# Three softmax batches cut at steps 2 and 8, and a gate made of Tanh and Square instead of Silu

### What is the reference?

```python
# 1. token scorer: the softmax runs over an axis of length one
h      = tanh(x @ W1 + b1); energy = h @ W2 + b2
h      = (x * softmax(squeeze(energy), axis=1)[..., None]).sum(axis=1)
# 2. recurrence over the 16 steps on layernorm(h), 32 blocks of 8x8 per position
k, v, q = x @ W_k.T, x @ W_v.T, x @ W_q.T
k_norm = k_t / (norm(k_t) + 1e-6)
delta  = v_t - einsum('bnij,bnj->bni', S, k_norm)
S_new  = tanh(S + einsum('bni,bnj->bnij', delta, k_norm))
Sq     = einsum('bnij,bnj->bni', S_new, q_t)
out    = Sq * silu(Sq)                       # the gate
h      = h + out
# 3. grouped feed forward: two steps (2048 rows) share one of 8 groups
h      = h + (layernorm(h) @ w1[g].T + b1[g]) @ w2[g].T + b2[g]
```

### What does the change do?

Three parts.

- The batches of softmax, deviations and key norms become steps 0-1, 2-7 and 8-15. The input comes in pieces of 2, 2, 4, 4, 4 steps, and the scorer runs once per piece. The keys ahead of the loop are four steps in two pairs. The small products of the later batches move from GpSimd (with its power function) to ScalarE's Exp and VectorE.
- The gate `read_sum * silu(read_sum)` becomes `(tanh(read_sum / 2) + 1) * half_sq`, with `half_sq = read_sum^2 / 2` from one more activation. Silu is used no longer.
- The roots of batch 1 are taken at the end of turn 0 on ScalarE (turn 1 before), those of batch 2 in turn 3 (turn 4 before). Each such place loads the Sqrt table, takes the roots and loads the Exp table.

```diff
-BATCHES = [(0, 4), (4, 8), (8, 16)]
-CHUNK = 4
-KEYS = [(0, 1), (1, 2), (2, 4), (4, 6), (6, 8), (8, 10), (10, 12), (12, 14), (14, 16)]
-REHEARSALS = 9
-KEYS_MID = {3: [7]}
-KEYS_END = {0: [4], 1: [5], 2: [6], 3: [8]}
-EXP_TURNS = {0: 1, 3: 2}
-WEIGHT_TURNS = {1: 1, 4: 2}
-ROOT_TURNS = {1: 1, 4: 2}
-GAIN_TURNS = {2: 1, 5: 2}
-NORM_TURNS = {2: 3, 5: 4, 7: 5, 9: 6, 11: 7}
+PIECES = [(0, 2), (2, 4), (4, 8), (8, 12), (12, 16)]
+BATCHES = [(0, 2), (2, 8), (8, 16)]
+SCORED = [1, 3, 5]
+KEYS = [(0, 2), (2, 4), (4, 6), (6, 8), (8, 10), (10, 12), (12, 14), (14, 16)]
+REHEARSALS = 6
+SCORE_TURNS = {1: 3, 2: 4}
+KEYS_END = {0: [3, 4], 1: [5], 2: [6, 7]}
+EXP_TURNS = {3: 2}
+ROOT_TURNS = {3: 2}
+GAIN_TURNS = {4: 2}
+NORM_TURNS = {1: 3, 4: 4, 5: 5, 7: 6, 9: 7, 11: 8}
 ...
 # GpSimd: exponential(), weights(), gains() are gone
             for n in range(STEPS):
                 if has(n - 1):
                     query_product(n - 1, 1)
-                if n in WEIGHT_TURNS:
-                    weights(WEIGHT_TURNS[n])
-                if n in GAIN_TURNS:
-                    gains(GAIN_TURNS[n])
+                if n == 1:
+                    unit_key(2)
                 if has(n + 1):
                     retrieve(n + 1, 0)
-                if n > 0 and n in EXP_TURNS:
-                    exponential(EXP_TURNS[n])
 ...
 # TensorE, ahead of the loop and in turn 0
             energies(0)
             turn_weights(1)
             keys(1)
-            keys(2)
             value(0, 0)
             value(0, 1)
             score(1)
-            keys(3)
+            score(2)
             turn_weights(2)
+            keys(2)
 ...
                     energies(1)
+                    energies(2)
                     query(0)
 ...
 # ScalarE, the gate
-                fn(gate_b, read_sum[:, m % 2], ACT.Silu).then_inc(silu_ready, 1)
+                fn(half_sq[:], read_sum[:, m % 2], ACT.Square, scale=math.sqrt(0.5)).then_inc(gate_ready, 1)
+                fn(gate_b, read_sum[:, m % 2], ACT.Tanh, scale=0.5).then_inc(gate_ready, 1)
 ...
 # ScalarE, ahead of the loop
-            load_set(ACT.Sqrt)
+            load_set(ACT.Sqrt, 1)
             deviations1(0)
-            raw_norms(0, 1)
+            raw_norms(0, 2)
+            load_set(ACT.Exp, 2)
             take_squares(1)
-            take_squares(2)
             take_keys(1)
-            take_keys(2)
-            raw_norms(1, 4)
-            load_set(ACT.Silu)
 ...
 # ScalarE, turn 0
                     score_tanh(1)
-                    take_squares(3)
-                    take_keys(3)
                     take_weights(2)
+                    take_energy(1)
+                    score_tanh(2)
                     squash(0, 1)
-                    take_energy(1)
+                    take_energy(2)
+                    take_squares(2)
+                    take_keys(2)
+                    take_exponential(1)
                 if has(n):
                     take_query(n)
 ...
                 if n > 0 and has(n):
                     squash(n, 1)
+                if n in EXP_TURNS:
+                    take_exponential(EXP_TURNS[n])
+                if n == 0:
+                    load_set(ACT.Sqrt, 3)
+                    deviations1(1)
+                    raw_norms(2, 6)
+                    load_set(ACT.Exp, 4)
                 if n in ROOT_TURNS:
+                    load_set(ACT.Sqrt, 5)
                     deviations1(ROOT_TURNS[n])
-                    raw_norms(*BATCHES[ROOT_TURNS[n]])
-                    load_set(ACT.Silu)
+                    raw_norms(6, 16)
+                    load_set(ACT.Exp, 6)
 ...
 # VectorE
             def gated(m):
-                tt(gate_b, read_sum[:, m % 2], gate_b, ALU.mult).then_inc(gated_ready, 1)
+                stt(gate_b, gate_b, 1.0, half_sq[:], ALU.add, ALU.mult).then_inc(gated_ready, 1)
 ...
             first_unit_key()
-            square_sums(1)
-            square_sums(2)
+            norms(1)
+            norm_reciprocals(1)
             for n in range(STEPS):
                 if has(n):
                     outer(n, 0)
                     if n > 0:
                         update(n, 0)
                 if n == 0:
-                    norms(1)
-                    norm_reciprocals(1)
                     centre(2)
+                    square_sums(1)
+                    moments_of(2, 4)
 ...
+                if n == 1:
+                    std_reciprocals(1)
+                    gains(1)
+                    norms(2)
+                    norm_reciprocals(2)
 ...
                 if has(n):
                     outer(n, 1)
 ...
                 if n == 0:
-                    norms(2)
-                    norm_reciprocals(2)
-                if n < CHUNKS - 1:
-                    moments_of((n + 1) * CHUNK, (n + 2) * CHUNK)
+                    moments_of(4, 8)
+                    shift(1)
+                    sum_reciprocals(1)
+                    weights(1)
+                    square_sums(2)
+                if n in (1, 2):
+                    moments_of(*PIECES[n + 2])
```

More of the change, by code:

```diff
@@ L11 @@
+import math
 from contextlib import ExitStack
@@ L34 @@
 WC_RING = 4
-BATCHES = [(0, 4), (4, 8), (8, 16)]
-PARTS = [(0, 1), (1, 2), (2, 4), (4, 8), (8, 10), (10, 12), (12, 14), (14, 16)]
-HEAD_PARTS = 3
-CHUNK = 4
-CHUNKS = STEPS // CHUNK
-KEYS = [(0, 1), (1, 2), (2, 4), (4, 6), (6, 8), (8, 10), (10, 12), (12, 14), (14, 16)]
-HEAD_KEYS = 3
+PIECES = [(0, 2), (2, 4), (4, 8), (8, 12), (12, 16)]
+WIDE = 4
+BATCHES = [(0, 2), (2, 8), (8, 16)]
+SCORED = [1, 3, 5]
+PARTS = [(0, 1), (1, 2), (2, 4), (4, 6), (6, 8), (8, 10), (10, 12), (12, 14), (14, 16)]
+KEYS = [(0, 2), (2, 4), (4, 6), (6, 8), (8, 10), (10, 12), (12, 14), (14, 16)]
+HEAD_KEYS = 2
 PAIR = 2
 SQUARES_RING = 4
-REHEARSALS = 9
-KEYS_MID = {3: [7]}
-KEYS_END = {0: [4], 1: [5], 2: [6], 3: [8]}
-SUM_TURNS = {0: [3], 1: [4], 2: [5], 3: [6, 7], 4: [8]}
-EXP_TURNS = {0: 1, 3: 2}
-WEIGHT_TURNS = {1: 1, 4: 2}
-ROOT_TURNS = {1: 1, 4: 2}
-GAIN_TURNS = {2: 1, 5: 2}
-NORM_TURNS = {2: 3, 5: 4, 7: 5, 9: 6, 11: 7}
+REHEARSALS = 6
+SCORE_TURNS = {1: 3, 2: 4}
+KEYS_END = {0: [3, 4], 1: [5], 2: [6, 7]}
+SUM_TURNS = {0: [], 1: [3, 4], 2: [5], 3: [6, 7]}
+EXP_TURNS = {3: 2}
+ROOT_TURNS = {3: 2}
+GAIN_TURNS = {4: 2}
+NORM_TURNS = {1: 3, 4: 4, 5: 5, 7: 6, 9: 7, 11: 8}
 DEVIATIONS = {m + 3: [m] for m in range(STEPS)}
@@ L65, in batch_of, with piece_of @@
     return next(b for b, (lo, hi) in enumerate(BATCHES) if lo <= step < hi)
+def piece_of(step):
+    return next(c for c, (lo, hi) in enumerate(PIECES) if lo <= step < hi)
 def reciprocals_for(step):
@@ L113, in vit_tower_kernel @@
         proj = {c: sb(f"w{c}", [P, KT, DIM]) for c in "kvq"}
-        th = sb("th", [P, CHUNK * P])
+        th = sb("th", [P, WIDE * P])
         energy = sb("energy", [P, STEPS])
@@ L145, in vit_tower_kernel @@
         read_sum = sb("read_sum", [P, 2, DIM])
+        half_sq = sb("half_sq", [P, DIM])
         h2 = sb("h2", [P, STEPS, DIM])
@@ L162, in vit_tower_kernel @@
         wc = sb("wc", [P, WC_RING, KT, DIM])
-        warm = sb("warm", [P, 1])
+        warm = sb("warm", [P, 8])
         late_raw = sb("late_raw", [P, 2, 6])
@@ L179, in vit_tower_kernel @@
         rows_in = {c: sem(f"w{c}_in") for c in "kvq"}
-        xt_in = [sem(f"xt_in{c}") for c in range(CHUNKS)]
-        x_in = [sem(f"x_in{c}") for c in range(CHUNKS)]
+        xt_in = [sem(f"xt_in{c}") for c in range(len(PIECES))]
+        x_in = [sem(f"x_in{c}") for c in range(len(PIECES))]
         group_in = [sem(f"group_in{i}") for i in range(RING)]
@@ L201, in vit_tower_kernel @@
         qry_taken, read_ready = sem("qry_taken"), sem("read_ready")
-        silu_ready, gated_ready = sem("silu_ready"), sem("gated_ready")
+        gate_ready, gated_ready = sem("gate_ready"), sem("gated_ready")
         h2_ready, nmean2_ok, stat2_ok, ve2_ok = sem("h2_ready"), sem("nmean2_ok"), sem("stat2_ok"), sem("ve2_ok")
@@ L220, in key_bank @@
         def key_bank(i):
-            bank = (mix_b, qry_b, rec_b, mix_b, mix_b, mix_b, mix_b, mix_b, mix_b)[i]
+            bank = rec_b if i == 1 else mix_b
             return bank[:, 0:(KEYS[i][1] - KEYS[i][0]) * DIM]
@@ L237, in score_bank @@
         def score_bank(c):
-            return fold_b if c < 2 else mix_b
+            return (fold_b, qry_b, fold_b, mix_b, mix_b)[c]
         block = ctx.enter_context(nc.Block())
@@ L246, in load_columns @@
             def load_columns(c):
-                lo, hi = c * CHUNK, (c + 1) * CHUNK
+                lo, hi = PIECES[c]
                 sp.dma_start(xt[:, :, lo * P:hi * P], x_cols[:, :, lo * P:hi * P]).then_inc(xt_in[c], 16)
             def load_rows(c):
-                lo, hi = c * CHUNK, (c + 1) * CHUNK
+                lo, hi = PIECES[c]
                 sp.dma_start(x[:, lo:hi], x_rows[:, lo:hi]).then_inc(x_in[c], 16)
@@ L261, in _ @@
             load_rows(0)
+            sp.dma_start(rows["q"][:], w_q).then_inc(rows_in["q"], 16)
             load_columns(1)
```

(92 more changed lines are left out.)

5 lines of the change are left out of this document (2 added, 3 removed).

### What does the profiler show before the change?

The page is one execution under the profiler, slowest core; times in us unless marked ns, Lnnn a source line. Parts: engine busy times, 40 slices in busy tenths (PEclk is TensorE's granted clock), DMA queues, the critical chain, the costliest instruction groups (busy, mean ns, idle before and its releaser), DMA issues.

```text
span 206.3 us, 3184 instructions; the slowest of 8 cores (200.1 to 206.3 us)
## 1 busy us (share of the span) xinstructions
PE 179.1 (87%) x994; PEld 148.7 (72%) x994; DVE 160.2 (78%) x240; ACT 133.3 (65%) x332; POOL 147.6 (72%) x122
## 2 busy tenths in 40 slices
PE   6389799498889699499999999999999999999973
PEld 6339486396678586388787877878787878788852
DVE  2055996986968949498979897989798797979732
ACT  2107765176644768886868767876868677689730
POOL 2000269985577969689899999999999999977400
PEclk9859999889999999979999999999999999999999
DMA  7899998720000190004700750192039000000102
GB/s 140 203 222 358 295 280 293 304 124 3 3 0 2 19 380 11 0 0 158 277 3 0 255 205 3 22 337 100 3 121 332 30 4 25 2 25 6 51 25 76
DMA packets 7015, 24.24 MB, mean 117 GB/s; under 512 B 852, under 2 KB 3030, under 8 KB 4950
## 3 DMA queue, kind: packets, MB, share of 16 engines
q1 hardware_dynamic: 6848, 23.90, 35.6%
q10 hardware_dynamic: 150, 0.13, 0.4%
HBM read 21.93 MB, written 2.10 MB: 116 GB/s over the span
## 4 chain that ended last, share of the span: by engine, by line
PE 56%; ACT 13%; POOL 12%; issue 9%; DMA 5%; DVE 3%; ACTq 0%; POOLq 0%; SPq 0%; DVEq 0%
PE rec_b L409 14%; PE fold_b L568 13%; POOL ret_prod L345 10%; PE mix_b L552 7%; DMA xt<-x_cols 5%; PE qry_b L460 5%; PE del L568 3%; PE del L460 3%; PE mix_b L460 3%; ACT qry L738 2%; PE del L409 2%; ACT state L729 2%; PE fold_b L447 2%; PE fold_b L409 2%; ACT L704 1%
## 5 line engine op out<-in xcount | busy, mean ns | idle before, releaser
L345 POOL TENSOR_TENSOR ret_prod<-state,key 128x1024 f32<-128x1024 f32 x30 | 59.2, 1974 | 17.1 <-ACT state L729 17.0
L356 POOL TENSOR_TENSOR out_prod<-state,qry 128x1024 f32<-128x1024 f32 x32 | 66.8, 2088 | 4.1 <-ACT qry L738 3.1
L974 DVE SCALAR_TENSOR_TENSOR upd<-del,gain_sq,key 128x1024 f32<-128x1024 f32 x32 | 40.9, 1279 | 20.2 <-PE del L409 20.2
L568 PE MATMUL fold_b<-w1g,w2g 128*128 128x257 f32 x224 | 54.7, 388 | 0.0
L568 PEld LDWEIGHTS fold_b<-w1g,w2g 128*128 128x128 f32 x224 | 42.1, 198 | 5.1
L409 PE MATMUL rec_b<-ident,ret_prod 128*128 128x128 f32 x240 | 32.9, 281 | 8.3 <-POOL ret_prod L345 8.2
L992 DVE TENSOR_REDUCE read_sum<-out_prod 128x128 f32<-128x1024 f32 x32 | 38.6, 1208 | 0.0
L409 PEld LDWEIGHTS rec_b<-ident,ret_prod 128*128 128x128 f32 x240 | 27.1, 144 | 15.3 <-POOL ret_prod L345 13.5
L985 DVE TENSOR_TENSOR state<-state,upd 128x1024 f32<-128x1024 f32 x30 | 36.6, 1221 | 1.0
L729 ACT ACTIVATE state<-state 128x1024 f32<-128x1024 f32 x30 | 31.5, 1050 | 0.0
L335 POOL TENSOR_TENSOR key<-key,nrecip 128x256 f32<-128x256 f32 x15 | 11.0, 731 | 22.5 <-DVE nrecip L961 22.5
(11 more groups left out here) (134 smaller groups left out, 254.2 us busy)
## 6 DMA issues: line engine op xcount, KB each, us to landing
w1g<-ffn_w SPq DMA_DIRECT2D x8, 1028.0 KB, 6.0
w2g<-ffn_w SPq DMA_DIRECT2D x8, 1024.0 KB, 8.6
xt<-x_cols SPq DMA_DIRECT2D x4, 512.0 KB, 12.3
x<-x_rows SPq DMA_DIRECT2D x4, 512.0 KB, 12.3
out<-h SPq DMA_DIRECT2D x16, 128.0 KB, 1.7
wk_rows<-w_k SPq DMA_DIRECT2D x1, 256.0 KB, 2.7
wv_rows<-w_v SPq DMA_DIRECT2D x1, 256.0 KB, 10.5
wq_rows<-w_q SPq DMA_DIRECT2D x1, 256.0 KB, 13.6
```

The costliest lines, as they stand in the source:

```text
L345: tt(ret_prod[:, h].rearrange("p (c i) -> p c i", i=BLK), state[:, (n - 1) % 2, h].rearrange("p (c i) -> p c i", i=BLK), key[:, n, h * HKE ...
L356: tt(out_prod[:, h].rearrange("p (n i j) -> p j n i", i=BLK, j=BLK), state[:, n % 2, h].rearrange("p (j n i) -> p j n i", j=BLK, i=BLK), q ...
L568: last = mm(unit_bank(u)[:, 0:DIM + 1], w2g[:, g % RING, o, h * P:(h + 1) * P], w1g[:, g % RING, o, :], start=(o == 0), stop=(o == OT - 1) ...
L974: stt(upd[:].rearrange("p (j c) -> p j c", j=BLK).rearrange("p j (n i) -> p j n i", i=BLK), del_b[h][:, 0:P].rearrange("p (n i) -> p n i", ...
```

### What were the times without the change?

| | |
|---|---|
| median of 3 runs | 210.36 us (208.82 to 210.66) |
| profiled execution, own time | 208.14 us |
| its span, slowest core | 206.3 us (cores 200.1 to 206.3) |
| PE, DVE, ACT, POOL busy | 179.1, 160.2, 133.3, 147.6 us |
| PE busy of 0 to 24, of 24 to 31 us | 17.82, 5.42 us |
| PE busy of 31 to 38, of 38 to 48 us | 5.22, 7.94 us |
| PE busy of 48 to 78, of 78 to 88 us | 26.46, 6.60 us |
| PE busy of 88 to 99, of 99 to 175 us | 11.00, 72.16 us |

### What was predicted before the run?

A chain of single operations bounds the head, recurrence waits turns 0 to 4, TensorE turn 5 on. The sum 2.5 - 1.3 + 3 - 1 = 3.2 us takes 210.4 to 207.2 us, between 203.5 and 211.0.

### Did it help?

The kernel now needs 2.3% more time.

The changed kernel took 214.82 us, the median of 4 runs (213.32 to 215.85), beside 210.51 us for the kernel before (208.82 to 212.08). The ratio is 1.0227 with a 95% interval of 1.0121 to 1.0332: slower, where faster was forecast, though the interval leaves open whether by as much as 2%. The profiled execution took 214.09 us; its span is 212.3 us on the slowest core (cores 208.0 to 212.3).

What follows compares the result with a forecast made beforehand.

Steps and rivals of the forecast that it cites:

- is only moved to turn 3 and is worth nothing: Root session of turn 4, with its table loads, moved to turn 3: priced at no gain and no cost.
- Ahead of the loop: Before turn 0: halved scorer product, smaller first piece and later square sums, less doubled keys, give about 2.5 us earlier.
- the second key step: Ahead of the loop: keys are two steps and not one, so their 1.12 us double.
- 1.3 us given back: Turn 0: the query stands behind an exponential that waits for a longer VectorE list, losing about 1.3 us.
- 3 us gained: Turn 1: power function and small products leave GpSimd, root session moves to the end of turn 0; 3 us for both.
- The gate: One more ScalarE operation of about 0.39 us a turn; four turns with norms at 0.2 to 0.4 cost about 1 us.
- The way named as the strongest to the other side: ScalarE limits every steady turn, turn 0 eats the head's gain: eleven turns at 0.4 us, 214 us; slower by over 1%: 0.12.

### Why was the prediction wrong?

The main cause of the slower time is the root session that moved from turn 4 to turn 3: ScalarE's square roots for deviations and key norms, between two table loads. From the start of step 4's product of state and key to that of step 5 the kernel before took 13.2 us and the changed one 18.2, a loss of 5.0 us; 2.0 us of it came back in the next turn. The 3.0 that stay are the largest single part of the 8.9 us by which the median core's span grew. The prediction said of these roots and table loads that the group "is only moved to turn 3 and is worth nothing". That is the first step that failed. I had counted its work, two table loads of 1.28 us and two roots, which is the same in either turn, and not what it waits for. In turn 3 its two inputs are not there yet. ScalarE stood between its table loads, on the slowest core, for 1.32 us until the variance came and for 3.62 us until the square sums of the last key pairs came, which VectorE takes at the end of the turn. The other work of ScalarE, and TensorE behind it, waited too: TensorE was busy for 2.58 of 8.60 us, where the kernel before has 7.99 in the same stretch.

Two runs show the cause. With the square sums moved into idle VectorE time in the middle of turn 3, and nothing else altered, the interval fell from 18.2 to 14.5 us with its neighbours unchanged, and the kernel stood at 1.0039 of the time before (0.9989 to 1.0090) instead of 1.0227. With the sums taken at the end of turn 2 instead, the ratio was 1.0128, since they held up turn 3's first outer product (3.0 us). Moving, in addition, the three small products of the batch (weight, its square, variance) from VectorE to GpSimd brought the ratio to 1.0048 and the interval from 14.5 to 12.0 us. The two effects, 3.7 and 2.5 us, together are more than the 5.0 us by which that interval had grown. No run put the session itself back into turn 4.

Ahead of the loop: forecast 2.5 us earlier, measured 2.3 (22.4 to 20.1 us at the first product of state and key). The number is right by luck in part: the second key step cost 2.2 us on the slowest core and not 1.1, since TensorE was at its lower clock level for these products on six of the eight cores (0.43 us apart; 0.22 on six cores of the kernel before), and the first scorer product waited for its weights.

Turns 0 and 1 are the second step that failed, and against the forecast the larger one: forecast 1.3 us given back and 3 us gained, so 1.7 us better; measured 4.5 us lost from step 1 to step 2 (12.6 to 17.1) and nothing gained in the interval behind it (10.4 to 10.5 in the median; 1.2 to 1.4 us gained on three cores that had run at a lower clock there before). The power function did leave GpSimd, where it had been the last work of turn 0 and not part of turn 1, but GpSimd was not what these turns waited for any more. Of the 4.5 us, 2.8 lie ahead of the first query. From the first product of state and key to TensorE's start on that query it was 2.0 us and is 4.9. TensorE has the same products to do up to there (14.4 us busy from the first scorer product on, and 14.5) and waits longer (1.5 us, and 2.4), 0.93 of it for the tanh of the scorer's new second piece. So the earlier head ran into TensorE's work: the first outer product came 1.6 us earlier (19.4 to 17.8 us, medians of the 8 cores), the query itself 0.6 us later (24.4 to 25.0). I have this from the traces alone. The exponential in front of the query, which the forecast charged with 1.3 us, cost nothing: from TensorE's start on the query to the first product of state and query it was 2.1 us and is 2.0. The rest of the 4.5 us, 1.8, lies behind that product, and most of it was tested: two key pairs through one bank at the end of turn 0 cost 1.4 us, and the same at the end of turn 2 cost 1.5 us, found by giving the second pair another bank. The forecast did not name this at all.

The gate: forecast 1 us, on the ground that ScalarE has no room in the turns with norms. On the kernel before, the gate alone gave 1.0022 (0.9958 to 1.0085), and by the traces 0.3 us over eight steady steps and 0.6 at the end. The place was right, since only the turns with norms grew, but each by 0.07 us and not by 0.2 to 0.4; that the sum comes near 1 us is luck, as it needs the 0.6 at the end, whose cause is open. The way named as the strongest to the other side had two halves. That turn 0 eats the whole gain of the head did happen. The 0.4 us in each of eleven turns did not, so it is luck that this way ends near the measured 214.82 us (210.4 and eleven times 0.4 are 214.8, not the 214 that was written). The rest of the way to the slower side came from the session that had been given the price zero, and from the shared bank.

Of what was measured, one more piece has no cause shown. The end of the kernel took 33.1 us in the changed kernel (median of the cores) and 31.9 to 32.0 in every experiment with the same gate. In the changed kernel the granted clock was 0.87 and 0.81 from 190 to 202 us with TensorE busy all the time, and 1.00 from 190 to 196 us in the run with the square sums in the middle of turn 3:

```profile
190.00:196.00 6.00, 6.00 (x27) 5.08 (x27) 5.07 (x11) 5.74 (x18) 3.33 (x3) 0.87 0.01 3
196.00:202.00 6.00, 6.00 (x27) 5.03 (x26) 3.24 (x10) 3.79 (x12) 2.16 (x5) 0.81 0.13 45
```

```profile
190.00:196.00 6.00, 6.00 (x32) 5.18 (x31) 4.81 (x11) 5.21 (x18) 3.35 (x4) 1.00 0.06 22
```

The changed kernel was not run again beside the others, so whether this belongs to the kernel or to the chip that it ran on stays open. It is about 1.2 us of the 8.9 by which the median spans differ, and part of the difference between the ratios 1.0227 and 1.0039 is therefore not the square sums.

### What carries over to other kernels?

An operation group that is moved to an earlier place is worth what its inputs allow there. Before pricing the move, list what each operation of the group waits for and find when the producer reaches it in the order of its own engine; a table load, or any switch of mode, in front of such a wait holds everything queued behind it. And look at which side of a link a filler stands: the same square sums cost nothing in front of the second outer product and 3 us in front of the first.

### What did the runs show of the hardware?

A VectorE product or difference of two SBUF operands of at most 128x8 elements took 0.16 to 0.17 us with GpSimd idle, and 0.42, 1.58, 1.84 or 1.88 us when it started beside a GpSimd product, ending within 0.1 us of that one's end. VectorE's big operations that read one operand from PSUM were not held: the state update took 1.22 us in every turn. In turn 0 it reads so on the slowest core of the changed kernel:

```profile
28.36 0.17 DVE L899 TENSOR_TENSOR weight_sq<-weight 128x6 f32<-128x6 f32 x1
28.41 2.08 POOL L333 TENSOR_TENSOR out_prod<-state,qry 128x1024 f32<-128x1024 f32 x1 [4.87 <-ACT qry L711]
28.56 1.84 DVE L902 TENSOR_TENSOR var<-weight_sq,moments 128x6 f32<-128x6 f32 x1
```

The product that started at 28.36, before GpSimd's, was not held; the one at 28.56 was held until 30.40. This is what the Trainium skill says in "SBUF — State Buffer", section "Who interferes with whom": a VectorE instruction with two SBUF inputs contends with a GpSimd instruction that reads SBUF, because the pair of ports that the two engines share is an exclusive lock. The traces of this case agree, with up to 1.7 us for a 0.17 us operation. Moving three such products from GpSimd, where they took 0.20 us each, to VectorE was thus a loss of its own: putting them back gave 2.5 us (with the square sums at the end of turn 2).

A load of ScalarE's table took 1.28 us and the next operation followed within 0.02 us, in all sessions of the changed kernel. What the session of turn 3 cost beyond its work was in its waits.
